# A third reader of the PSUM ring: ScalarE copies one item per burst of sums to SBUF for VectorE

**Profiler page.** The page is one execution under the profiler, slowest core; times in us unless marked ns, Lnnn a source line. Parts: engine busy times, 40 slices in busy tenths (PEclk is TensorE's granted clock), DMA queues, the critical chain, the costliest instruction groups (busy, mean ns, idle before and its releaser), DMA issues.

```text
span 194.5 us, 4051 instructions; the slowest of 8 cores (193.1 to 194.5 us)
## 1 busy us (share of the span) xinstructions
PE 187.5 (96%) x1390; PEld 114.8 (59%) x1390; DVE 135.9 (70%) x139; ACT 45.0 (23%) x119; POOL 131.7 (68%) x154
## 2 busy tenths in 40 slices
PE   6999989999999999999999999999999999999995
PEld 5467445465546656475576466555665665567682
DVE  1499598776588697687897877969888799910000
ACT  3405524533303303130321030310304000010032
POOL 2798888888985877959887865997768588000000
PEclk9999999999999999999999999999999999999999
DMA  5999933433899262344431344431000000000000
GB/s 84 269 266 358 318 136 83 136 72 116 208 281 301 88 168 93 115 109 137 107 120 53 117 121 117 128 107 41 3 0 0 3 0 2 3 0 0 0 3 0
DMA packets 9102, 20.75 MB, mean 107 GB/s; under 512 B 2301, under 2 KB 2574, under 8 KB 9082
## 3 DMA queue, kind: packets, MB, share of 16 engines
q1 hardware_dynamic: 6570, 18.19, 30.8%
q0 software_dynamic: 2048, 2.10, 5.2%
q10 hardware_dynamic: 464, 0.19, 0.7%
HBM read 20.48 MB, written 0.00 MB: 105 GB/s over the span
## 4 chain that ended last, share of the span: by engine, by line
PE 91%; DVE 5%; issue 2%; ACT 1%; DVEq 0%; ACTq 0%
PE T L518 47%; PE z L539 19%; PE turn L488 8%; DVE prod L460 4%; PE turn L551 3%; PE T L551 3%; PE turn L560 2%; PE turn L498 2%; PE T L536 2%; PE z L488 2%; PE T L589 2%; DVE prod L441 1%; PE T L595 1%; PE turn L554 0%; PE T L554 0%
## 5 line engine op out<-in xcount | busy, mean ns | idle before, releaser
L460 DVE TENSOR_TENSOR prod<-T,p 128x1024 f32<-128x1024 f32 x95 | 110.7, 1218 | 23.5 <-PE T L518 23.0
L518 PE MATMUL T<-pT,w 64*128 64x256 f32 x780 | 102.0, 391 | 2.2 <-DVE prod L460 1.7
L518 PEld LDWEIGHTS T<-pT,w 64*128 64x128 f32 x780 | 73.8, 186 | 31.5 <-issue 26.8
L359 POOL DMA_INDIRECT stage<-tbl,idx x64 | 61.6, 963 | 12.9 <-issue 4.7
L539 PE MATMUL z<-prod,consts_sb 128*32 128x512 f32 x300 | 37.8, 599 | 0.0
L379 POOL TENSOR_TENSOR prod<-prod 128x512 f32<-128x512 f32 x24 | 30.0, 1276 | 7.8 <-DVE prod L460 7.8
L369 POOL TENSOR_TENSOR prod<-prod 128x256 f32<-128x256 f32 x32 | 23.6, 737 | 11.1 <-DVE prod L460 10.6
L401 ACT COPY pT<-turn 128x256 f32<-128x256 f32 x17 | 6.3, 373 | 91.2 <-PE turn L498 77.9
L407 ACT COPY p<-turn 32x256 f32<-32x256 f32 x68 | 24.7, 363 | 0.8
L441 DVE TENSOR_SCALAR prod<-prod,row_of_sb 128x512 f32<-128x512 f32 x32 | 18.6, 656 | 4.0 <-ACT prod L393 4.0
L539 PEld LDWEIGHTS z<-prod,consts_sb 128*32 128x32 f32 x300 | 7.9, 109 | 17.8 <-issue 17.8
(11 more groups left out here) (39 smaller groups left out, 57.8 us busy)
## 6 DMA issues: line engine op xcount, KB each, us to landing
w<-param SPq DMA_DIRECT2D x25, 512.0 KB, 4.3
looked_tables<-tbl SPq DMA_DIRECT2D x8, 224.0 KB
w_sb<-w SPq DMA_DIRECT2D x7, 256.0 KB, 6.7
stage<-tbl,idx POOLq DMA_INDIRECT x64, 2.8
w<-param SPq DMA_DIRECT2D x2, 256.0 KB, 7.1
w_sb<-w SPq DMA_DIRECT2D x1, 512.0 KB, 8.7
looked_tables<-tbl SPq DMA_DIRECT2D x8, 26.0 KB
w<-param SPq DMA_DIRECT2D x1, 128.0 KB, 2.5
```

What stands on the lines that cost most here:

```text
L359: pool.indirect_dma_start(out=stage[:, n % STAGES, c, x, :], out_offset=None, in_=tables[f][:, :], in_offset=bass.IndirectOffsetOnAxis(ap= ...
L460: dve.tensor_tensor(to, sums, ps, ALU.mult).then_inc(prod_ready, 1)
L518: mm = pe.matmul(T[:, ring(n) + WIDE * t + B * h:ring(n) + WIDE * t + B * (h + 1)], w[rows, n % W_ITEMS, P * h:P * (h + 1)], values, start ...
```

**Old kernel.**

- time, median of 3 runs: 196.12 us (195.94 to 196.36)
- the profiled execution's own time: 196.19 us
- its span on the slowest core: 194.5 us (8 cores: 193.1 to 194.5)
- TensorE matmul busy: 187.5 us (96%)
- VectorE busy: 135.9 us (70%)
- ScalarE busy: 45.0 us (23%)
- GpSimd busy: 131.7 us (68%)
- chain that ended last: PE 91%, DVE 5%, issue 2%, ACT 1%

**Reference program.**

```python
e = jnp.stack([tbl_0[ids[:, 0]], ..., tbl_39[ids[:, 39]]], axis=1)      # (2048, 40, 64)
p = e[:, rowidx]                                                        # 780 pairs i < j
q = e[:, colidx]
z = jnp.einsum('bie,fie,bif->bi', p, param, q)                          # param (64, 780, 64)
h = jnp.concatenate([z, dense_ctx], axis=1)
h = jnp.maximum(h @ W_top1 + b_top1, 0.0)                               # 796 -> 512
h = jnp.maximum(h @ W_top2 + b_top2, 0.0)                               # 512 -> 256
y = h @ W_top3                                                          # 256 -> 1
```

**Modification.** ScalarE copies 18 items (13, 17, 22, 28, 34, 40, 44, 50, 55, 59, 67, 68, 74, 79, 83, 86, 91 and 96) out of PSUM into two places in SBUF that a part of `looked_tables` lends. They are the items n - 3 for each burst behind an item n from 15 to 99, if they are quads. VectorE waits for the copy and multiplies it; TensorE may write item n as soon as the copy of item n - 3 is done. In ScalarE's order the copy of item m comes behind the couple whose turn is ahead of item m, and ahead of the couple whose turn is ahead of item m + 1. All other items are as before.

```diff
--- before.py
+++ after.py
@@ -38,6 +38,7 @@
 LAST_QUADRANTS = 3
 CTX_ROW = 32 * LAST_QUADRANTS
 EARLY_COUPLES, EARLY_LEAD, TURN_LEAD = 6, 1, 3
+PARKS, PARK_FROM = 2, 12
 WARM_UP, SPACED_FROM, SPACER = 5, 3, 200
 
 
@@ -150,6 +151,8 @@
 
 
 BURSTS, GROUPS, PLACES = plan_bursts()
+
+PARKED = sorted({n - RINGS for n, items in BURSTS if PARK_FROM + RINGS <= n < FIRST_LAST and ITEMS[n - RINGS].kind == "quad"})
 CLOSING = [max(x for x in range(len(BURSTS)) if GROUPS[x] == g) for g in range(FULL_GROUPS)]
 
 
@@ -237,6 +240,8 @@
         w2 = sb("w2_sb", [P, M1, H2])
         h1 = looked_tables[:, 0:2, :, :].rearrange("p k t e -> p (k t e)").rearrange("p (m b) -> p m b", b=B)
         h2 = looked_tables[:, 2, :, :].rearrange("p t e -> p (t e)").rearrange("p (m b) -> p m b", b=B)
+        parked = looked_tables[:, 2 * NL - 4:2 * NL, :, :].rearrange("p k t e -> p (k t e)").rearrange(
+            "p (n c) -> p n c", n=PARKS)
         y_sb = sb("y_sb", [1, B])
         zeros = prod[:, 0, 0, 0, :]
         spacer = sb("spacer", [P, 2, SPACER])
@@ -286,6 +291,7 @@
         T_ready = sem("T_ready")
         prod_ready = sem("prod_ready")
         added = sem("added")
+        parked_ready = sem("parked_ready")
         reduced = sem("reduced")
         z_taken = sem("z_taken")
         h1_summed = sem("h1_summed")
@@ -411,7 +417,18 @@
                 act.wait_ge(reduced, 1 + CLOSING[g])
                 act.copy(zs[:, g, :], z[:, :]).then_inc(z_taken, 1)
 
+            def park(n):
+                i = PARKED.index(n)
+                act.wait_ge(T_ready, n + 1)
+                if i == 0:
+                    act.wait_ge(onehot_used, SLICES * NL)
+                if i >= PARKS:
+                    act.wait_ge(prod_ready, PARKED[i - PARKS] + 1)
+                act.copy(parked[:, i % PARKS, :], T[:, ring(n):ring(n) + 2 * WIDE]).then_inc(parked_ready, 1)
+
             for n in range(NI):
+                if n - 1 in PARKED:
+                    park(n - 1)
                 for F in turn_before.get(n, ()):
                     take_couple(F)
                 for x in bursts_after.get(n, ()):
@@ -443,12 +460,16 @@
 
             def products(n):
                 item = ITEMS[n]
-                dve.wait_ge(T_ready, n + 1)
+                if n in PARKED:
+                    dve.wait_ge(parked_ready, PARKED.index(n) + 1)
+                else:
+                    dve.wait_ge(T_ready, n + 1)
                 if n == ONEHOT_SLOT:
                     dve.wait_ge(onehot_used, SLICES * NL)
                 if n >= PROD_RING:
                     dve.wait_ge(reduced, burst_of(n - PROD_RING) + 1)
-                sums = T[:, ring(n):ring(n) + 2 * WIDE].rearrange("p (t h b) -> p t h b", t=2, h=2)
+                sums = parked[:, PARKED.index(n) % PARKS, :] if n in PARKED else T[:, ring(n):ring(n) + 2 * WIDE]
+                sums = sums.rearrange("p (t h b) -> p t h b", t=2, h=2)
                 to = prod[:, n % PROD_RING, :, :, :].rearrange("p h t b -> p t h b")
                 k = item.quads[0]
                 if item.kind == "single":
@@ -504,7 +525,9 @@
                 for c, (a, _) in enumerate(CHUNKS):
                     if a == n:
                         pe.wait_ge(w_loaded[c], 16)
-                if n >= RINGS:
+                if n - RINGS in PARKED:
+                    pe.wait_ge(parked_ready, PARKED.index(n - RINGS) + 1)
+                elif n >= RINGS:
                     pe.wait_ge(prod_ready, n - RINGS + 1)
                 if n in FIRST_ITEM:
                     pe.wait_ge(p_ready, max(f // 2 for f in item.fields) + 1)
```

**Effect.** The kernel now needs 3.5% more time.

The kernel became slower: 203.44 us (median of 4 runs, 202.80 to 203.56) against 196.24 us for the kernel before in the same comparison, a ratio of 1.035 with a 95% interval of 1.032 to 1.038. The forecast was 196.9 us with a range up to 198.2 us: the direction was right, the size was not.

A forecast was written before the change was run, and what follows sets the result against it. The prediction took TensorE to bound the kernel where the change acts. Early delays of 1.5 us, minus 1.0 us won by release, plus 0.3 us lost near the end, made +0.8 us: 196.9 us, range 195.7 to 198.2 us.

The forecast's parts named there:

- The first step: Where the change acts, TensorE waits for VectorE's products only 1.7 us in all; earlier release wins about 1.0 us.
- The copy's length: ScalarE's copy of 128x1024, extrapolated from 0.59 us for 128x512, was estimated at about 1.0 us.
- A product stays at about 1.2 us: VectorE's product of a parked item keeps its length of about 1.2 us, so VectorE's work is not less.
- The parked items 13, 17 and 22 behind a couple: ScalarE takes a couple first; bursts after items 16, 20 and 25 lose 0.5, 0.6 and 0.4 us, together about 1.5 us.
- A net gain of 0.7 us from item 25 on: From about 62 us, release wins about 1.0 us at some six bursts; later products lose about 0.3 us near the end.
- The strongest way to the other side: The three early delays are absorbed and every late wait goes, giving about 195.2 us; chance of faster 0.18.

**Why the prediction was wrong.**

**The cause of the outcome.** The change made the kernel 7.2 us slower because the product of a parked item, one of the 18 that ScalarE copies, starts late, behind the copy, and, reading SBUF, can then be stopped by GpSimd. Between the bursts (the matmuls that sum products into `z`) behind items 12 and 104 the kernel before took 125.64 us on core 0 and the changed one 132.95 us, 7.31 us more. With the same copies and the same early release, but with products from SBUF that did not wait for the copy, it was 127.20 us, 1.56 us more than before. With the wait kept, but with GpSimd's additions replaced by memsets, it was 128.91 us, 3.27 us more. The early release is in both and hides about 1.2 us in each; if it is counted once, the parts make about 6.1 us, and 1.2 us arise only where both come together. Most plainly that is the last stretch, from the burst behind item 70 to the one behind item 104: 0.96 and 0.64 us by themselves, 3.81 us together. The loss lies in two places: 2.8 us where three parked items stand behind a couple on ScalarE, and 3.8 us at the end, where all six products from SBUF met an addition.

**The first step, that TensorE waits little for products and the early release wins about 1.0 us: right.** With the SBUF operand and products in time, copies and early release took the kernel from 198.43 to 197.68 us, 0.75 us less, and the stretch from 128.43 to 127.20 us.

**The copy's length: right.** It was extrapolated to about 1.0 us and took 1012 ns.

**"A product stays at about 1.2 us": this failed.** The 18 products from SBUF took 1562 ns on average and up to 2.18 us; the others stayed at 1.21 us. Before the change the product had one operand in PSUM and one in SBUF; the change gave it two in SBUF. One product began at 149.21 us during the second of two of GpSimd's additions, which ended at 150.31 us, and ended 1.08 us behind them at 151.39 us, so it stood still until they were over. With memsets instead of additions the same products took 1229 ns, and one that began 0.23 us before a memset's end took 1.23 us too. The Trainium skill, page "SBUF — State Buffer", section "Who interferes with whom", says: "A DVE instruction with two SBUF inputs contends with a GpSimd instruction that reads SBUF", and not with one that only writes. This case's traces agree on both halves, 1562 ns against additions and 1229 ns against memsets. The forecast had no term for this. By itself, with the products in time, it cost 2.2 us of the time, of which 1.3 us fell up to item 25, where on core 0 the products of items 13, 17 and 22 took 1.62, 1.61 and 1.57 us; beside the late start, taking it away gave back 3.0 us.

**The parked items 13, 17 and 22 behind a couple: right in kind, too small.** ScalarE first makes a couple's five copies, and the bursts behind items 16, 20 and 25 wait for the products of these three. The forecast was 0.5, 0.6 and 0.4 us, together 1.5 us. From burst to burst on core 0 it was 0.79, 0.76 and 1.22 us, together 2.77 us. With memsets it was 0.80, 0.77 and 0.63 us, so the first two are mostly the queue on ScalarE (the product of item 13 took 0.2 us more than the rest in both), and about half of the third is a blocked product, which took 1.82 us. Parking only from item 28 on gave exactly the old length, 19.39 us.

**A net gain of 0.7 us from item 25 on: this failed, and it is the largest miss.** The forecast was 1.0 us won by the release and 0.3 us lost near the end, where later products hold up other items. It was 0.73 us lost up to the burst behind item 70, and 3.81 us after it. Up to item 70 the release was worth what was forecast (62.97 against 61.88 us with products in time), but the wait for the copy took that back: even with memsets the stretch was 63.00 us, 0.43 us over the kernel before. In the last stretch the SBUF operand with products started in time cost 1.09 us; the late start without additions cost 0.64 us net of the release; both together cost 3.81 us. The two make each other worse. On core 0 all six products from SBUF began here while GpSimd was in an addition of about 1.25 us, four of them 0.2 to 0.4 us after it had started, and took 1.45 to 2.18 us. With products started in time four of the six took 1.22 us, three of them begun ahead of the addition, and GpSimd paid: its 128x512 additions went from 1276 to 1453 ns. VectorE had little slack to work the delays off: it was busy 17.33 of the 20 us from 140 to 160 us in the kernel before.

**The strongest way to the other side**, that the three early delays would be absorbed and every late wait go, did not come: none of the early delays was absorbed. The range of 195.7 to 198.2 us lacked a term for the product's length, which was taken over from rows in which it read PSUM.

**What stays open.** The kernel before with memsets took 198.39 us although core 0 ran the stretch in the old 125.64 us; what delayed five other cores by 0.5 to 2.3 us there was not found, so the 3 us that the memsets gave back in the changed kernel are a lower bound if the same disturbance is in it. It does not touch the last stretch, which was 43.7 us on all eight cores with memsets as without; there the changed kernel went from 47.5 to 44.3 us on all eight.

**What to carry to other kernels.**

Moving an operand from PSUM to SBUF changes more than who reads PSUM: here a VectorE product with both operands in SBUF was held up by GpSimd's additions (1.56 us on average against 1.21 us), so price such an operation by a row of that form, beside GpSimd's load at that place, and not by the row of the PSUM form. A copy that frees a buffer early also stands in front of its own consumer; where consumers run in order, ask what VectorE would have done at that moment (here 1.0 us of waiting per item, 17.9 us over 18 items, and more where the copying engine is busy). Price what the late start does to other engines as well: it can move an instruction from ahead of a rival's to behind it.

**What the runs showed of the hardware that was not expected.**

- A product with both operands in SBUF, 1.23 us when nothing held it, took up to 2.18 us when it began during one of GpSimd's additions, and 3.60 us where three additions followed one another (in the kernel with copies and early release, but products that did not wait for the copy). In the changed kernel ten of 18 were held so on each core, and each ended 1.08 or 1.09 us behind the addition. Beside memsets it took 1.23 us.
- It works the other way too. With the products in time, GpSimd's 128x512 additions rose from 1276 to 1453 ns. A gather's issue on GpSimd, 963 ns on average and at most 1.22 us on any core before, took up to 2.0 us in the changed kernel; with memsets in place of the additions it still took up to 1.94 us.
- Where TensorE waited most (the kernel whose late products also held the ring), its mean granted clock was 0.83 between 60 and 80 us, so part of that stretch ran at 1.2 GHz instead of 2.4 GHz; matmuls were busy for 17.17 of those 20 us. In the kernel before it was 1.00 in every stretch that was read between 20 and 195 us.
